# Adaptive layer norm, attention and mixture of experts on 8 cores: the front reordered, the shift of the first norm added late

### What does this kernel compute?

```python
mod = (silu(c) @ wmod).reshape(4, 6, 1, -1)
sa, ca, ga, sb, cb, gb = (mod[:, i] for i in range(6))
h = layernorm(x) * (1 + ca) + sa              # first norm: scale ca, shift sa
q, k, v = (einsum('bsd,hed->bhse', h, W) for W in (W_Q, W_K, W_V))   # 16 heads of 128
pattern = softmax(causal(q @ k.T * scale))
x = x + ga * einsum(pattern @ v, W_O)
h = layernorm(x) * (1 + cb) + sb
x = x + gb * ffn(h)                           # 8 experts, top 2, and a shared one
```

### What was edited?

The four scale parts of `mod` come first, with four tiles of x ahead of them; x tiles from the fifth on are requested only once the third scale part has landed. VectorE then only multiplies, quarter by quarter, as tokens land, and TensorE projects the values of heads 0 to 3 (`V(0)` and `V(1)`) between the tiles. Keys and queries of head 0 follow, from buffers of their own, and after them the four shift parts `M(0..3)`. The shift is added to `hT` after that, for the later heads. For what was projected without it, TensorE multiplies the shift by the weights (96 one-column products), and VectorE adds the result to keys and queries of head 0 and to the outputs of heads 0 to 3. Heads 0 and 1 no longer carry `V(1)`; the casts are spread as 4, 4, then 7 a head to head 11, and 3 in heads 12 and 13. The weights `V(2)` and `V(3)` are requested behind the bias products.

```diff
-MOD_FRONT = (0, 4, 1, 5, 2, 6, 3, 7)
+MOD_FRONT = (4, 5, 6, 7, 0, 1, 2, 3)
@@ def woven(h):
-        if h < 14:
+        if 2 <= h < 14:
             yield from units_v(h // 2 + 1, range(4) if h % 2 == 0 else range(4, 8))
@@
+HEAD_CASTS = {h: 4 if h < 2 else 7 if h < 12 else 3 for h in range(14)}
+def order_front():
+    steps = [("X", s) for s in range(4)] + [("M", j, 0, DC) for j in MOD_FRONT[:4]]
+    for gq in range(4):
+        for i in range(4):
+            steps += [("V", i // 2, 2 * gq + i % 2, 0, 2 * DC)]
+            if gq < 3:
+                steps += [("X", 4 * gq + 4 + i)]
+    steps += [("K", 0, q, 0, DC) for q in range(4)] + [("Q", 0, q, 0, DC) for q in range(2)]
+    return steps + [("M", j, 0, DC) for j in MOD_FRONT[4:]] + [("bias",)]
@@ tensor_program
+            def bias():
+                t.wait_ge(dv_sa, 1)
+                for i, w in enumerate((w0["K"], w0["Q"], wvb[0], wvb[0], wvb[1], wvb[1])):
+                    for d in range(DC):
...
+                        mm = t.matmul(trf[:, i:i + 1], wd, sa_bf[:, d:d + 1], start=(d == 0), stop=(d == DC - 1))
+                mm.then_inc(pe_bias, 1)
@@ vector_program
             def mixed(h, pair):
...
+                if h < 4:
+                    v.tensor_scalar(zp[pair][:, h * 256:(h + 1) * 256], pz[:, hb * 256:(hb + 1) * 256],
+                                    biases[:, 2 + h:3 + h], None, ALU.add).then_inc(dv_zp, 1)
+                    return
@@
-            for d in range(DC):
-                v.tensor_scalar(hT[:, d * 2048:(d + 1) * 2048], hT[:, d * 2048:(d + 1) * 2048],
-                                modc[:, 16 + d:17 + d], modc[:, d:d + 1], ALU.mult, ALU.add).then_inc(dv_htm, 1)
...
+                    if s % 4 == 3:
...
+                        for d in range(DC):
+                            c0 = d * 2048 + s // 4 * 512
+                            op = v.tensor_scalar(hT[:, c0:c0 + 512], hT[:, c0:c0 + 512], modc[:, 16 + d:17 + d], None,
+                                                 ALU.mult)
+                        op.then_inc(dv_htg, 1)
+            for j in MOD_FRONT[4:]:
+                mod(j)
+                v.wait_ge(dv_mod, mod_done[j])
...
+                if j == 3:
+                    v.tensor_copy(sa_bf[:, :], modc[:, 0:DC]).then_inc(dv_sa, 1)
+                for d in range(4 * j, 4 * j + 4):
+                    v.tensor_scalar(hT[:, d * 2048:(d + 1) * 2048], hT[:, d * 2048:(d + 1) * 2048], modc[:, d:d + 1], None,
+                                    ALU.add).then_inc(dv_htm, 1)
+            v.wait_ge(pe_bias, 1)
+            v.tensor_copy(biases[:, :], trf[:, 0:6]).then_inc(dv_bias, 1)
...
+            v.tensor_scalar(kb[0][:, :], kb[0][:, :], biases[:, 0:1], None, ALU.add)
...
+            v.tensor_scalar(qb[0][:, :], qb[0][:, :], biases[:, 1:2], None, ALU.add).then_inc(dv_bias, 1)
@@ sync_program
+                if x == 4:
+                    y.wait_ge(*ring_loaded(("M", 6, 3)))
                 y.dma_start(xl[x % 3][:, :], d_ximg[x, :, :]).then_inc(s_x[x % 3], 16)
@@ gpsimd_program
+            for n in range(16):
                 ring_load(n)
             wv_load(0)
             wv_load(1)
+            g.wait_ge(s_tab0, 16)
+            g.dma_start(w0["K"][:, :], d_wk[0, :, :]).then_inc(s_w0, 16)
+            g.dma_start(w0["Q"][:, :], d_wq[0, :, :]).then_inc(s_w0, 16)
+            for n in range(16, nl):
+                ring_load(n)
+            wv_load(2)
+            wv_load(3)
```

More of the change, by code:

```diff
@@ L160, in woven @@
         yield from units_q(h + 1)
-        if h < 14:
+        if 2 <= h < 14:
             yield from units_v(h // 2 + 1, range(4) if h % 2 == 0 else range(4, 8))
-        else:
+        elif h == 14:
             yield ("wo", 0), 0.0
@@ L216, in order_heads @@
             o.more = woven(h)
-        total = (160.0 if h // 2 + 1 < 8 else 96.0) + 16 * len(MOD_HEAD.get(h, ()))
+        left = HEAD_CASTS.get(h, 0)
+        total = (160.0 if 2 <= h < 14 else 96.0) + 16 * len(MOD_HEAD.get(h, ()))
         if h == 15:
@@ L232, in order_heads @@
             o.weave(total * w / GAPS)
[L233 to L236, removed]
+            if it[0] == "T" and it[1:] != (0, 0) and (it[1] < 3 or it[2] % 2 == 0) and left:
+                o.add(("cast", ncast))
+                ncast += 1
+                left -= 1
         if h < 15:
             o.rest()
[L239 to L242, removed]
+        for _ in range(left):
+            o.add(("cast", ncast))
+            ncast += 1
     o.add(("x1ld", 5))
@@ L280, in order_ffn, with order_norm1 @@
     return steps
+def order_front():
[7 more added lines that the diff above has]
+    return steps + [("M", j, 0, DC) for j in MOD_FRONT[4:]] + [("bias",)]
+FRONT = order_front()
+def order_norm1():
+    out = []
+    for a, b in ((0, 4), (4, TC)):
+        for i in range(a, b + 2):
+            out += [("stats", i)] if i < b else []
+            out += [("scale", i - 1)] if a < i <= b else []
+            out += [("turned", i - 2)] if i >= a + 2 else []
+    return out
+NORM1 = order_norm1()
 HEADS = order_heads()
@@ L399, in build_nc @@
     rl = small("rl", 8, F32)
+    sa_bf = small("sa_bf", DC, BF16)
+    biases = small("biases", 6, F32)
     assert o <= 3 * KB, o
@@ L489, in build_nc @@
     pe_mod = sem("pe_mod")
+    pe_bias = sem("pe_bias")
     pe_k = sem("pe_k")
@@ L527, in build_nc @@
     dv_ht = sem("dv_ht")
+    dv_htg = sem("dv_htg")
     dv_htm = sem("dv_htm")
+    dv_sa = sem("dv_sa")
+    dv_bias = sem("dv_bias")
     dv_max = sem("dv_max")
@@ L547, in build_nc @@
     s_rA = [sem(f"s_rA{i}") for i in range(NRING)]
+    s_w0 = sem("s_w0")
     s_wv = [[sem(f"s_wv{i}_{k}") for k in range(2)] for i in range(2)]
@@ L592, in at_o, with at_v @@
         return 4 * (7 - l) + dch + 1
+    v_pos = {st[1:3]: i + 1 for i, st in enumerate(st for st in FRONT if st[0] == "V")}
+    def at_v(g, cp):
+        return v_pos[(g, cp)] if g < 2 else 8 * g + cp + 1
+    w0 = {"K": pb[1], "Q": pb[2]}
     def evicted(u):
@@ L602, in evicted @@
         if u[0] == "V":
-            return ac_v, 8 * u[1] + u[2] + 1
+            return ac_v, at_v(u[1], u[2])
         return dv_o, 2 * at_o(u[1], u[2]) - 1
[L606 to L609, removed]
+    pj_seq = []
+    for step in FRONT + HEADS + FFN:
         if step[0] in ("M", "K", "Q", "V", "O") and step[-2] == 0:
@@ L616, in pj_of @@
         return pj[:, b * 512:(b + 1) * 512]
-    ring = [("M", j, dq) for j in MOD_FRONT for dq in range(4)] + [("K", 0), ("Q", 0)]
+    ring = [("M", j, dq) for j in MOD_FRONT for dq in range(4)]
     for h in range(15):
@@ L736, in mod @@
                     u = ("M", j, d // 4)
+                    if d == 0 and j == MOD_FRONT[0]:
+                        t.wait_ge(dv_init, DV_SREP)
                     if d == 0 and pj_pos[("M", j)] >= 2:
@@ L747, in keys @@
                 ps = pj_of(("K", h, q))
-                wk = ring_buf(("K", h))
+                wk = ring_buf(("K", h)) if h else w0["K"]
                 if d0 == 0:
                     t.wait_ge(*evicted(pj_seq[pj_pos[("K", h, q)] - 2]))
-                    if q == 0:
+                    if q == 0 and h:
                         t.wait_ge(*ring_loaded(("K", h)))
+                    elif q == 0:
+                        t.wait_ge(s_w0, 32)
                 for d in range(d0, d1):
-                    if h == 0 and q == 0:
+                    if h == 1 and q == 0:
                         t.wait_ge(dv_htm, d + 1)
@@ L762, in queries @@
                 ps = pj_of(("Q", h, q))
-                wq = ring_buf(("Q", h))
+                wq = ring_buf(("Q", h)) if h else w0["Q"]
                 if d0 == 0:
                     t.wait_ge(*evicted(pj_seq[pj_pos[("Q", h, q)] - 2]))
-                    if q == 0:
+                    if q == 0 and h:
                         t.wait_ge(*ring_loaded(("Q", h)))
@@ L778, in values @@
                     t.wait_ge(*evicted(pj_seq[pj_pos[("V", g, cp)] - 2]))
+                    if g < 2:
+                        t.wait_ge(dv_htg, cp // 2 + 1)
                     if cp == 0:
@@ L789, in values @@
                     mm.then_inc(pe_v, 1)
+            def bias():
+                t.wait_ge(dv_sa, 1)
+                for i, w in enumerate((w0["K"], w0["Q"], wvb[0], wvb[0], wvb[1], wvb[1])):
+                    for d in range(DC):
+                        if i < 2:
+                            wd = w[:, d * 128:(d + 1) * 128]
+                        else:
+                            c0 = (d % 8) * 256 + (i % 2) * 128
+                            wd = w[d // 8][:, c0:c0 + 128]
+                        mm = t.matmul(trf[:, i:i + 1], wd, sa_bf[:, d:d + 1], start=(d == 0), stop=(d == DC - 1))
+                mm.then_inc(pe_bias, 1)
             def scores(h, l):
@@ L797, in scores @@
                     t.wait_ge(s_cg, 64)
-                    t.wait_ge(ac_ht, TC)
-                    t.wait_ge(dv_ht, TC)
+                    t.wait_ge(dv_bias, 3)
                 else:
```

(94 more changed lines are left out.)

### Where does the old version spend its time?

The page is one execution under the profiler, slowest core; times in us unless marked ns, Lnnn a source line. Parts: engine busy times, 40 slices in busy tenths (PEclk is TensorE's granted clock), DMA queues, the critical chain, the costliest instruction groups (busy, mean ns, idle before and its releaser), DMA issues.

```text
span 2097.6 us, 31316 instructions; the slowest of 8 cores (2054.7 to 2097.6 us)
## 1 busy us (share of the span) xinstructions
PE 1860.5 (89%) x11847; PEld 1095.8 (52%) x11971; DVE 759.0 (36%) x1381; ACT 468.5 (22%) x740; POOL 317.3 (15%) x549
## 2 busy tenths in 40 slices
PE   2448899999999999999769999999898898999598
PEld 1224566666666666666434444655554554555243
DVE  3442234444444444444446641111011111110187
ACT  2331222233222223322212330111111011011111
POOL 1110011111111111100100013222121221211121
PEclk9778888899999999999879999999999999999799
DMA  9997388999999999984596496988998999999976
GB/s 213 234 210 120 51 111 119 126 123 137 133 140 131 141 133 139 133 114 70 105 168 212 143 188 124 203 203 227 189 247 223 190 248 213 209 242 189 237 267 254
DMA packets 85336, 359.77 MB, mean 172 GB/s; under 512 B 13952, under 2 KB 14592, under 8 KB 75648
## 3 DMA queue, kind: packets, MB, share of 16 engines
q0 software_dynamic: 66624, 281.35, 77.4%
q1 hardware_dynamic: 18560, 76.34, 10.1%
HBM read 524.93 MB, written 86.64 MB: 292 GB/s over the span
## 4 chain that ended last, share of the span: by engine, by line
PE 70%; DMA 18%; DVE 6%; issue 4%; ACT 2%; POOL 1%; DVEq 0%; SPq 0%; POOLq 0%; ACTq 0%
PE pj L785 11%; PE pj L756 9%; PE sc L928 8%; DMA rD<-wd 7%; PE pj L769 5%; PE sc L892 5%; PE pj L892 5%; PE pj L847 4%; PE pj L958 4%; DMA xl<-ximg 3%; DMA gy<-yd,slots 3%; PE pz L834 3%; PE sc L804 3%; PE pj L741 3%; DMA wo<-wo 2%
## 5 line engine op out<-in xcount | busy, mean ns | idle before, releaser
L928 PE MATMUL sc<-xgT,rD 128*128 128x320 bf16 x2048 | 281.3, 300 | 1.3 <-DVE xgT L1231 1.3
L756 PE MATMUL pj<-hT,rA 128*128 128x512 bf16 x995 | 244.1, 396 | 9.6 <-DVE hT L1266 3.0
L785 PE MATMUL pj<-wv,hT 128*128 128x256 bf16 x2048 | 251.7, 278 | 0.7 <-issue 0.7
L928 PEld LDWEIGHTS sc<-xgT,rD 128*128 128x128 bf16 x2048 | 201.0, 98 | 81.3 <-issue 1.4
L1354 ACT ACTIVATE pb<-sc,negm 128x2048 bf16<-128x2048 f32 (+7 forms) x128 | 155.4, 1218 | 389.0 <-DVE negm L1113 273.7
L1113 DVE TENSOR_REDUCE negm<-sc 128x1 f32<-128x2048 f32 (+7 forms) x128 | 169.2, 1354 | 192.1 <-PE sc L806 191.8
L785 PEld LDWEIGHTS pj<-wv,hT 128*128 128x128 bf16 x2048 | 200.4, 100 | 30.2 <-issue 2.1
L1129 DVE COPY pt<-trf 128x1024 bf16<-128x1024 bf16 (+1 forms) x160 | 102.0, 638 | 188.6 <-PE trf L819 188.5
L756 PEld LDWEIGHTS pj<-hT,rA 128*128 128x128 bf16 x1024 | 101.5, 101 | 130.6 <-issue 43.4
L741 PE MATMUL pj<-rA,silu_rep 128*128 128x512 bf16 x363 | 98.3, 421 | 34.2 <-DMA rA<-wmod 22.1
L769 PE MATMUL pj<-hT,rA 128*128 128x512 bf16 x512 | 127.9, 390 | 0.1
(11 more groups left out here) (145 smaller groups left out, 2107.0 us busy)
## 6 DMA issues: line engine op xcount, KB each, us to landing
rA<-wmod POOLq DMA_DIRECT2D x96, 512.0 KB, 22.5
rD<-wbf POOLq DMA_DIRECT2D x84, 512.0 KB, 17.0
rD<-wd POOLq DMA_DIRECT2D x64, 512.0 KB, 20.3
wbf<-wg POOLq DMA_DIRECT2D x42, 512.0 KB, 28.9
wbf<-wu POOLq DMA_DIRECT2D x42, 512.0 KB, 28.4
xl<-ximg SPq DMA_DIRECT2D x16, 1024.0 KB, 11.5
yd<-yp SPq DMA_DIRECT2D x32, 512.0 KB, 7.4
rD<-wg POOLq DMA_DIRECT2D x22, 512.0 KB, 14.3
```

The costliest lines, as they stand in the source:

```text
L756: mm = t.matmul(ps, wk[:, d * 128:(d + 1) * 128], hT[:, d * 2048 + q * 512:d * 2048 + (q + 1) * 512], start=(d == 0), stop=(d == DC - 1))
L785: mm = t.matmul(ps[:, k * 256:(k + 1) * 256], hT[:, c0:c0 + 128], wvb[g % 2][d // 8][:, (d % 8) * 256:(d % 8 + 1) * 256], start=(d == 0), ...
L928: mm = t.matmul(sc[:, 1024 + w * 512:1024 + w * 512 + CAP], ring2_buf(u)[:, d * 128:(d + 1) * 128], xgT[e % 2][:, d * CAP:(d + 1) * CAP], ...
```

### How fast was the old version?

| what | value |
|---|---|
| time, median of 3 (lowest to highest) | 2091.02 us (2089.38 to 2100.56) |
| profiled execution, its own time | 2099.43 us |
| its span, slowest core (of 2054.7 to 2097.6 us) | 2097.6 us |
| TensorE busy | 1860.5 us, 89% |
| VectorE busy | 759.0 us, 36% |
| ScalarE busy | 468.5 us, 22% |
| GpSimd busy | 317.3 us, 15% |
| chain that ended last: TensorE, DMA, VectorE | 70%, 18%, 6% |

### What was expected?

Transfers were taken to bound the front until about 165 us, then TensorE, which also bound heads 0 and 1. Gain 28 from the heads, minus 17 for later scores, minus 1, is 10 us: 2081 us, range 2062 to 2098.

### What happened to the run time?

The edit cost 1.8% of the run time.

The changed kernel took 2131.14 us against 2090.2 for the kernel before: the ratio is 1.0183, 95% interval 1.0133 to 1.0232, so 28 to 48 us slower. The forecast was 10 us faster. One of the changed kernel's four executions (2326.69 us) had the cores of one die at a lower clock; it is in the median and not in the ratio.

The account below looks back on a forecast made before the run.

Parts of the forecast that it names:

- the last tile of x at 150 us: Front: some 30 MB ahead of the last tile at 214 GB/s, about 145 us, plus a few for held-back x.
- The held-back tiles: Front: x tiles requested late, claimed to cost a few us on top of about 145 us of transfers.
- Keys and queries were to be done at 197: Front, head 0: after the last four value steps end at 178, keys and queries take 19 us.
- the 14 and 19 assumed: Front: the last four value steps, a quarter of 56 us, then keys and queries at 19 us.
- The shift parts were to take 30 us: Front after the queries: 3 of 8 MB ready, other 5 MB through one queue at 170 GB/s; shift there at 228.
- The 96 one-column products at 100 ns and the additions: End of the front: products at the cost of a weight load, with VectorE's additions 12 us more; scores at 240.
- V(1) was to give 28 us: Heads 0 and 1: losing 28 us of filler shortens them by 28, less 1 or 2 for thinner filler.
- The strongest way to the other side that was named: Front: value steps lag the tiles at clock 0.66 to 0.75, 12 us; softmax in heads 5 more; about 2098 us.

### Why was the prediction wrong?

The main cause of the measured outcome: the parts of `mod` were lined up on TensorE with nothing beside them, twice, and each time their 8 MB of weights had to pass a ring of six 512 KB buffers that is refilled only as TensorE uses them. No tile of x was turned in the first stretch, and TensorE had no other work in the second. With the shift parts moved back between the value steps the front was 27.0 us shorter and the ratio fell from 1.0183 to 1.0073. With the scale parts moved back between the tiles, and the hold on the fifth tile's request dropped, it was 29.2 us shorter and the ratio 1.0086. With both, and turning ahead of the value steps, the same computation ran at 0.9944 of the kernel before. The extra work of the change, then, is not what made it slower than the kernel before. It did cost: V(1) put in the front of the kernel before took 28 us, where the changed front is 65 us longer; the rest, 37 us, is the order and the products for the shift behind it.

Point by point, with core 4 for the terms of the sum (the front was forecast to end, with the scores, at 240 us; it ended at 288.5):

- The forecast divided 30 MB by 214 GB/s and had the last tile of x at 150 us and scaled at 164. This step failed and is the largest. The tile landed at about 180 and was scaled at 205. The sum of bytes over the rate holds only if the engines are kept full, and they moved 127 and 137 GB/s from 25 to 75 us. All six buffers of the ring stood full until TensorE had turned four tiles, the hold kept the fifth tile back, and then TensorE, bound to program order, did four parts of `mod` and no tile. The held-back tiles were given a few us. With the hold alone taken away the front was 7 us shorter, though the engines then moved 223 and 165 GB/s in these 50 us; with the scale parts between the tiles as well, 22 more. So it is the order, and not the rate, that the sum left out.
- Keys and queries were to be done at 197. They were done at 242.8, 46 us late, 41 of them inherited from the line above. The last value steps took 17.0 us and keys and queries 20.7, together 5 more than the 14 and 19 assumed.
- The shift parts were to take 30 us, 5 MB at 170 GB/s, where TensorE needs 14. Mechanism right, size a little low: 39 us (242.8 to 282.0), with two waits of 15 us and most of the products at the lower of the two clock levels (granted clock 0.54 from 250 to 275). The forecast saw this wait and took it as a price of the change, as large as the gain of 28 us in the heads. With these parts between the value steps it was gone, for 27 us of front.
- The 96 one-column products at 100 ns and the additions were to take 12 us. They took 6.5. The products took 2.71 us, 28 ns each.
- V(1) was to give 28 us in heads 0 and 1, less 1 or 2. The direction held and the size was off. On the six cores that ran heads 1 and 2 at full clock in both kernels, heads 0 to 2 went from 156.2 to 136.2, 20 us; on core 4 TensorE was busy for 26 us less there and idle, mostly in waits for the softmax, for 5 more. V(1) added to the front of the kernel before, with the casts left as they were, cost 28 us of front and gave 12 back in these heads, ratio 1.0093. There TensorE waited 4.4 to 8.6 us on every core for the weights of a query projection.
- The other 12 us that the heads gave back in the mean were not forecast, and are luck and effect in about equal parts. Luck: cores 0 and 1 ran heads 0 to 2 of the kernel before at granted clocks of 0.80 to 0.83, 24 us longer than their neighbours, 6 us in the mean, in the one execution that was profiled. Effect, as far as is shown: in the kernel before TensorE waited, in head 11 above all, for the weights of a key projection, 3.2 to 8.5 us on six cores, and head 11 took 57.4 us in the mean; in the changed kernel it took 52.7 on every core, without the wait. The change issues part of the casts two heads later, in heads 12 and 13, but their placement was not tried alone, and with the combined order three cores waited 4.6 to 6.5 us there again, three others 1.3 to 2.1.
- The strongest way to the other side that was named, value steps that don't keep up with the tiles, gave 2098 us. Undone in part, by turning two tiles ahead, it was worth 3.9 us of front. The right rival was in the diff: a run of four parts of `mod` on a ring of six.

The Trainium skill, Perfetto Trace Analysis, section Optimization Strategy, says that where a kernel has regimes with different most-contended engines, interleaving them may improve it. By that rule, the runs agree: the change pulled two regimes apart, and putting the scale parts and the shift parts back gave 29 and 27 us of front.

What stays open: the combined order's front missed the middle of its expectation by 15 us; later value steps, among loads that compete, are read from its chain and not tried. Open, too, is how much the placement of the casts is worth, in heads 0 to 2 and in head 11.

### What carries over to other kernels?

Before moving work on an in-order engine, ask of each new run of like steps how many bytes they need and how many buffers may hold them. A ring refilled on use hides loads only while something else stands between its uses. Dividing bytes by the best rate of the profile gives a floor for a stretch, and it is a forecast only if the issue rows say that something can always be under way. Filler taken out of a stage with waits returns less than its own length; here 20 of 28 us. And a stage made shorter has the same transfers in less time: where they were left as they were, a load came up to 8.6 us late and only 12 of the 28 us came back.

### What did the runs show of the hardware?

Products with one moving column are far cheaper than their weight loads look. In the changed kernel's groups from 240 to 290 us 96 such products with 96 loads of 128x128 weights, shown as 165 ns and 104 ns each, end within 2.71 us in the chain of waits, 28 ns a pair, at a granted clock of 0.50. With the shift parts between the value steps the same 96 ran at a clock of 1.00 and took 2.39 us, 25 ns a pair. So the times shown for these rows overlap one another, and a mean of such a row is not a rate.

```profile
L852 PE MATMUL trf<-sa_bf,wv 128*128 128x1 bf16 x64 | 1.8, 165 | 0.0
L852 PE MATMUL trf<-sa_bf,pb 128*128 128x1 bf16 x32 | 1.0, 165 | 2.1 <-DVE sa_bf L1343 2.1
```

The Trainium skill, TensorE: Matmul & The Clock Gate, section Back-to-back issue gap, puts 1 to 64 columns at about 60 cycles at full clock, an issue floor near 25 ns; the 25 ns measured at a clock of 1.00 agree, and at 0.50 the pair took 28 ns and not twice as long. The same section has a sustained 131 ns a product at 512 columns, and about 216 ns for one product by itself. This case's 64 key products, each with a weight load, took 13.81 us at a clock of 1.00, 216 ns each, so here the measurement decides against the 131.

The DMA engines were full at different rates. In the changed kernel they were counted as fully busy (1.04) at 161 GB/s from 250 to 275 us, with loads through the ring alone under way. With the scale parts between the tiles they were so (1.03 and 1.02) at 223 and 241 GB/s from 25 to 75. So a busy share near 1 does not give the rate.
